# Recurrence stage of a three-part decoder layer: the matmuls of two output chunks issued alternately into two PSUM banks

**Trace summary.** How to read it: one execution, slowest core, us unless ns; L and a number is a source line. 1 busy time by engine, 2 the same in 40 slices (tenths; PEclk the granted TensorE clock), 3 DMA queues, 4 the chain that set the end, 5 groups by cost and what they waited for, 6 DMA issues and landing times. The chain is left out here.

```text
span 2098.5 us, 36788 instructions
## 1 busy us (share of the span) xinstructions
PE 1903.3 (91%) x12922; PEld 1743.1 (83%) x12923; DVE 1176.0 (56%) x2054; ACT 1021.8 (49%) x1595; POOL 466.8 (22%) x670
## 2 busy tenths in 40 slices
PE   5699999999999999985989995699998989899996
PEld 4499999999999999974989994598888888888895
DVE  4555555555555555544677773355555565465663
ACT  4355555555555555442444441456555555465662
POOL 1111111111111111111335454222122232122111
PEclk8799999999999999997999997799999999998898
DMA  7300000000000000004435442876656566484650
GB/s 265 119 11 31 30 30 30 30 30 30 31 30 30 30 30 30 20 21 154 139 118 150 144 124 85 310 248 212 231 177 217 201 231 219 176 285 160 225 181 14
DMA packets 123839, 253.44 MB, mean 121 GB/s; under 512 B 13059, under 2 KB 13219, under 8 KB 123200
## 3 DMA queue, kind: packets, MB, share of 16 engines
q1 hardware_dynamic: 113248, 224.26, 31.5%
q0 software_dynamic: 10464, 27.29, 3.6%
HBM read 207.47 MB, written 47.15 MB: 121 GB/s over the span
## 5 line engine op out<-in xcount | busy, mean ns | idle before, releaser
L68 PE MATMUL pH<-XEh,W1h 128*128 128x256 f32 (+1 forms) x1024 | 297.0, 290 | 30.6 <-issue 28.5
L68 PE MATMUL pM<-Uh,Wgh 128*128 128x256 f32 x1152 | 323.3, 281 | 0.0
L69 PE MATMUL pM<-Ul,Wgh 128*128 128x256 f32 x1152 | 322.9, 280 | 0.0
L70 PE MATMUL pM<-Uh,Wgl 128*128 128x256 f32 x1152 | 322.0, 280 | 0.0
L70 PE MATMUL pH<-XEh,W1l 128*128 128x256 f32 (+1 forms) x1024 | 297.9, 291 | 0.0
L69 PE MATMUL pH<-XEl,W1h 128*128 128x256 f32 (+1 forms) x1024 | 297.7, 291 | 0.0
L68 PEld LDWEIGHTS pH<-XEh,W1h 128*128 128x128 f32 x1024 | 207.4, 203 | 31.4 <-issue 29.3
L526 DVE SCALAR_TENSOR_TENSOR TI<-TI,U 128x256 f32<-128x256 f32 x96 | 63.1, 657 | 291.6 <-ACT BE L468 291.6
L68 PE MATMUL pM<-XTh,Wih 128*128 128x256 f32 x768 | 223.4, 291 | 2.0 <-DVE XTl L494 2.0
L69 PE MATMUL pM<-XTl,Wih 128*128 128x256 f32 x768 | 217.2, 283 | 0.0
L70 PE MATMUL pM<-XTh,Wil 128*128 128x256 f32 x768 | 217.1, 283 | 0.0
(11 more groups left out here) (211 smaller groups left out, 4379.9 us busy)
## 6 DMA issues: line engine op xcount, KB each, us to landing
raw<-in_W SPq DMA_DIRECT2D x128, 1024.0 KB, 7.2
x<-X SPq DMA_DIRECT2D x64, 256.0 KB, 2.4
X<-in_x SPq DMA_DIRECT2D x16, 512.0 KB, 4.1
R<-in_x SPq DMA_DIRECT2D x16, 512.0 KB, 3.6
x<-R SPq DMA_DIRECT2D x16, 512.0 KB, 2.8
XA<-x SPq DMA_DIRECT2D x32, 256.0 KB, 3.7
R<-x SPq DMA_DIRECT2D x32, 256.0 KB, 3.2
out_dram<-X SPq DMA_DIRECT2D x32, 256.0 KB, 2.4
```

What stands on the lines that cost most here:

```text
L68: mm(out, ah, bh, start=start and k == 0, stop=False)
L69: mm(out, ah, bl, start=False, stop=False)
L70: last = mm(out, al, bh, start=False, stop=stop and k == n - 1)
```

**Old kernel.**

| | before |
|---|---|
| median of 3 executions | 2103.26 us |
| lowest, highest | 2099.27, 2104.57 us |
| the profiled execution's span | 2098.5 us |
| TensorE (PE) busy | 1903.3 us (91%) |
| VectorE (DVE) busy | 1176.0 us (56%) |
| ScalarE (ACT) busy | 1021.8 us (49%) |
| GpSimd (POOL) busy | 466.8 us (22%) |
| pM matmuls, source lines L68, L69, L70 | 1920 each |

**Computes.**

```python
def _L0_attn_ref(x, Wi, conv_w, conv_b, Wg, bg, forget_base, Wo):   # x is layer-normed, 512 wide; HID = 768
    gi = jnp.einsum('ntc,hc->nth', x, Wi)
    gate, u = jnp.split(gi, 2, axis=-1)
    u = causal_depthwise_conv4(u, conv_w) + conv_b
    fg = jnp.einsum('nth,gh->ntg', u, Wg) + bg
    forget, inp = jnp.split(fg, 2, axis=-1)
    alpha = jnp.exp(-8.0 * jax.nn.softplus(forget_base) * jax.nn.sigmoid(forget))
    beta = jnp.sqrt(1.0 - alpha ** 2 + 1e-06)
    xt = beta * jax.nn.sigmoid(inp) * u
    h[t] = alpha[t] * h[t - 1] + xt[t]
    return jnp.einsum('nth,ch->ntc', jax.nn.gelu(gate, approximate=False) * h, Wo)

x = x + _L0_attn_ref(_layernorm(x), ...)
x = x + _L0_xattn_ref(_layernorm(x), ctx_768, ...)
x = x + _L0_ffn_ref(_layernorm(x), ...)
```

**Patch.** A product no longer stands alone: two products of neighbouring chunks (two u chunks, two Gelu chunks, or the forget and the input gate of one chunk) are issued together, one matmul to each bank in turn. The matmuls, their operands and their number are the same, and so is the order in which ScalarE reads the banks. TensorE waits once for each pair, for both banks to be free, and both products of a pair end together.

```diff
+def split_two(mm, outs, pairs_a, pairs_b):
+
+    n = len(pairs_a)
+    for k in range(n):
+        ((ah, al), (xh, xl)), ((bh, bl), _) = pairs_a[k], pairs_b[k]
+        for j, (a, b, x) in enumerate(((ah, bh, xh), (ah, bh, xl), (al, bl, xh))):
+            last = (mm(outs[0], a, x, start=k == 0 and j == 0, stop=k == n - 1 and j == 2),
+                    mm(outs[1], b, x, start=k == 0 and j == 0, stop=k == n - 1 and j == 2))
     return last
...
-            def product(out_use, i, pairs, offset=0, skip_free=False):
+            def products(out_use, i, pairs_a, pairs_b, offset=0, skip_free=False):
 
                 if not skip_free:
-                    pe.wait_ge(mm_free, USES * i + out_use + offset - RING + 1)
-                split(pe.matmul, pM[:, out_use % RING, 0:TB], pairs).then_inc(mm_done, 1)
-
-            def in_product(i, chunk, use, **kw):
+                    pe.wait_ge(mm_free, USES * i + out_use + 1 + offset - RING + 1)
+                for mm in split_two(pe.matmul, [pM[:, (out_use + n) % RING, 0:TB] for n in range(2)], pairs_a, pairs_b):
+                    mm.then_inc(mm_done, 1)
+
+            def in_pairs(chunk):
                 s = slice(chunk * P, (chunk + 1) * P)
-                product(use, i, [((w["Wih"][:, k, s], w["Wil"][:, k, s]), (XTh[:, k, :], XTl[:, k, :]))
-                                 for k in range(DC)], **kw)
+                return [((w["Wih"][:, k, s], w["Wil"][:, k, s]), (XTh[:, k, :], XTl[:, k, :])) for k in range(DC)]
+
+            def gate_pairs(chunk):
+                s = slice(chunk * P, (chunk + 1) * P)
+                return [((w["Wgh"][:, m, s], w["Wgl"][:, m, s]), (Uh[:, m, :], Ul[:, m, :])) for m in range(HC)]
 
             def u_products(i, first=False, offset=0):
                 pe.wait_ge(xlo_done, 2 * (i + (1 if offset else 0)) + 2)
-                for k in range(HC):
-                    in_product(i, HC + k, k, offset=offset, skip_free=first and k < RING)
+                for k in range(0, HC, 2):
+                    products(k, i, in_pairs(HC + k), in_pairs(HC + k + 1), offset=offset, skip_free=first and k < RING)
 
             def body(i, first, last):
-                for k in range(HC):
-                    in_product(i, k, HC + k)
+                for k in range(0, HC, 2):
+                    products(HC + k, i, in_pairs(k), in_pairs(k + 1))
                 if not last:
                     transposes(i + 1)
                 pe.wait_ge(u_done, HC * (i + 1))
                 for k in range(HC):
-                    for half in range(2):
-                        s = slice((half * HC + k) * P, (half * HC + k + 1) * P)
-                        product(2 * HC + 2 * k + half, i, [((w["Wgh"][:, m, s], w["Wgl"][:, m, s]),
-                                                            (Uh[:, m, :], Ul[:, m, :])) for m in range(HC)])
+                    products(2 * HC + 2 * k, i, gate_pairs(k), gate_pairs(HC + k))
                 if not last:
                     u_products(i, offset=USES)
```

More of the change, by code:

```diff
@@ L70, in split @@
         last = mm(out, al, bh, start=False, stop=stop and k == n - 1)
+    return last
+def split_two(mm, outs, pairs_a, pairs_b):
[5 more added lines that the diff above has]
+                    mm(outs[1], b, x, start=k == 0 and j == 0, stop=k == n - 1 and j == 2))
     return last
```

**Estimate beforehand.** In the first stage, TensorE and the ScalarE, VectorE and GpSimd chain before the output projection were taken to set block length. Tanh (6 us) plus stall (1 to 3 us) gave +6 to +9 us: 2110.5 us, between 2099 and 2120.

**After the run.** Faster: a run takes 0.74% less time than it did.

| | before | after |
|---|---|---|
| median of 4 executions | 2102.41 us | 2085.26 us (2082.58 to 2089.82) |
| the profiled execution's span | 2098.5 us | 2084.4 us |
| TensorE busy | 1903.3 us | 1898.6 us |
| mean granted clock of TensorE | 0.945 | 0.949 |

The ratio after to before is 0.9926, 95% interval 0.9909 to 0.9943: 0.7% faster. (The kernel before has one more execution here than in the table ahead of the prediction.

A forecast was written before the change was run, and what follows sets the result against it.

The forecast's parts named there:

- the frame of the sum: Whole kernel: only first-stage terms were added, the longer Tanh chain and the new stall, together +6 to +9 us.
- The matmuls' distance stays: TensorE's matmuls: spacing stays 0.118 us for 256 columns and 0.234 us for 512, so alternating banks saves nothing.
- The strongest way to the other side: 5760 pM matmuls: one-bank accumulation costs 11 ns each, alternating hides it; about 2048 us; faster overall given 0.13.
- One more Tanh behind each pair: ScalarE, before each first-stage output projection: one more Tanh after the last pair, 0.37 us a block, 6 us over 16.
- A stall at the fifth gate pair: TensorE, first stage: fifth pair waits for the third's second bank, 0.05 to 0.2 us a block, 1 to 3 us.

**Why the prediction was wrong.**

The prediction was 2110.5 us, slower by 0.4%, with a range from 2099 to 2120 us. Measured were 2085.26 us against 2102.41 us, 0.7% faster.

**The main cause.** The change made TensorE's program 24 instructions shorter, ahead of the experts' part, by waiting once for two products. That part (769.5 us long, not touched by the diff) then ran in 752.2 us, because TensorE paused less, mostly just behind branches of its program: 35.5 instead of 48.2 us of pauses with no engine or data behind them. The other 4.6 us of the 17.3 us are busy time (702.1 and 697.6 us for the same matmuls) and fit the clock: behind the longer pauses the matmuls run at the lower level for some microseconds, and over two loop iterations with the same matmuls the granted clock rose from 0.94 to 0.98. The split between pause and clock is read from the traces and was not tried by itself.

That the place of the program is the cause was shown both ways. With the 24 instructions put back and the banks still alternating, the experts' part took 766.6 us and the kernel 2104.67 us. With the instructions taken out and no alternation, it took 751.9 us and the kernel 2084.77 us. With the first stage untouched, 232 idle instructions ahead of the experts' work (256 more than the change has there) gave 750.4 us for the part, and 256 of them gave 769.4 us, as before. (Neither kernel was faster as a whole, 2106.18 and 2123.34 us, since the idle instructions put the part off by 23 and 27 us.) So 256 instructions count as none and 24 do not; a shorter period that divides 256 but not 24, such as 64, is not ruled out.

The rows fit how the Trainium skill, in "Runtime: NRT & Kernel Launch", section "Instruction fetch mechanics", describes instruction fetch: in blocks of 16 KiB or 256 instructions, with a stall when a taken branch leaves the current window of two blocks. By that rule a shift of 256 instructions changes nothing and a shift of 24 can, and the runs agree (769.4 against 769.5 us, and 752.2 us). On the window they do not: TensorE's loop over the blocks of the first stage, 815 instructions or more than three blocks of 256, turned about six times without a packet of that size. One queue of the profile carries instructions in packets of 16,384 bytes, 103 of them in both kernels; so their number did not change, only how long TensorE stood still. That its pauses are waits for such packets fits but is not shown, since the profile does not say which engine a packet is for.

**The step that failed** is the frame of the sum: it added up only what happens in the first stage (+6 to +9 us), and took the parts behind it as fixed. That the single wait for a pair makes the program shorter was put at nothing, without a reason; it was worth -17.3 us in the experts' part. All other points are small beside the 17 us from there.

**The matmuls' distance stays.** Right: 0.118 us for 256 columns with one bank and with two in turn. The strongest way to the other side, that accumulating into one bank costs 11 ns a matmul and alternating hides it, did not happen. The kernel did get faster, but by another mechanism.

**One more Tanh behind each pair, 0.37 us a block or 6 us in all.** Both products of a pair were taken to end together, so that one more Tanh stands between the last pair and the output projection. The mechanism was right and the size too large. The forget gate's product ends one matmul, 0.12 us, before the pair does, so that its Tanh starts earlier by as much, and the last Tanh came only 0.25 us later (0.45 instead of 0.20 us after the next matmul's issue). The wait before the output projection grew from 13.6 to 17.7 us over the 16 blocks, and the first stage from 807.7 to 811.3 us. With the single wait but without the alternation the stage took 807.3 us, so the alternation is what costs.

**A stall at the fifth gate pair, 1 to 3 us.** The fifth pair writes the banks of the third, and the second of these was expected to come free just too late. The stall did not come. In the changed kernel that bank was read until 443.42 + 0.47 = 443.89 us, and the fifth pair started at 444.05 us, 0.12 us behind the matmul ahead of it, as any other. The reason is the same 0.12 us: counted back from the next part's first matmul, the bank came free 0.24 us later than before (8.64 instead of 8.88 us ahead of it), not 0.37 us, and the pair started 8.48 us ahead of it.

With both terms at their measured size and the experts' part unchanged, the sum would have been 2102.4 + 3.6 = 2106.0 us. The alternating kernel with both waits, whose program is as long as before, took 2104.67 us, 1.0016 times the kernel before (0.9997 to 1.0034), which fits 3.6 us and also nothing.

**What stays open.** Why TensorE pauses longer in one place than in the other is not shown: which branch crosses into a block that is not at hand, if that is the mechanism, can't be read from these traces. Whether yet another place would be faster was not tried: the kernels have only two places modulo 256. How much of the experts' part varies from one execution to the next was not traced either; the whole kernel before spread over 18 us in 20 executions, which is why the medians and the repeated pattern of pauses carry the argument.

**What to carry to other kernels.**

When a change adds or removes instructions ahead of a part with runtime branches or a long loop, compare the traces part by part before crediting the change: here the touched stage lost 3.6 us and an untouched one gained 17.3 us. A control that keeps the instruction count (or the edit's waits alone, without its idea) tells the two apart at once. Alternating between PSUM banks matmul by matmul bought nothing here: it left the distance of the matmuls at 0.118 us and let the reader start later.

**What the runs showed of the hardware.**

- 24 instructions earlier in TensorE's program made a branching part of 770 us 17 us shorter; 256 instructions later moved it by 0.1 us, though the part's start had moved by 27 us (one traced execution each).
- The same turn of a loop with branches inside paused TensorE for 6.6 us in one place and 3.6 us in the other; the shift also made small new pauses (1.25 to 1.5 us, three of them, ahead of a matmul in the middle of a product).
- The instruction queue moved 103 packets of 16,384 bytes in both kernels (all engines together): the pauses became shorter without fewer packets.
- TensorE's idle instructions are not cheap: 232 of them, each with two waits that were already met, sat in a pause of 44.1 us where before it waited 20.2 us for data, and 256 of them in one of 46.5 us. That is at most 0.19 us each.
- Between about 203 and 525 us, while the first stage's loop of 815 (803) counted instructions turned about six times, neither trace has a packet of 16,384 bytes in the instruction queues; in the experts' loop of 2265 there are about eleven in each turn (22 in two turns, for all engines together).
